# A gated MLP written out over eight chunks instead of looped, with the last layer's output summed and stored chunk by chunk

## The chip, the cores and the metric

The kernel runs on one core of one Trainium2 chip. The metric is the device time of one execution in microseconds (us), as the median of several runs. The core has five engines with queues of their own: TensorE (PE, with weight loads shown apart as PEld), VectorE (DVE), ScalarE (ACT), GpSimd (POOL) and SyncE (SP), which here only issues transfers.

## The reference, cut to what matters

One transformer block on an input of 4 sequences of 1024 tokens, width 128. An attention with 16 heads comes first, then a small network of two layers; each of the two does a local attention and a gated MLP. The end of it, as the reference writes it:

```
# inside each of the two layers (x: batch 4, 1024 tokens, 128 features; HID = 341)
h = shift_token(x)
h = layernorm(h) * lg + lb
h = h @ w1 + b1                      # 128 -> 2 * 341
a, g = split(h)
h = a * gelu(g)
x = x + h @ w2 + b2                  # 341 -> 128
# after both layers, in the outer block
x = x_before + gb * ffn(...)         # gb: one factor for each feature and sequence
```

## The kernel before

Features lie on the 128 partitions and tokens along the row. `m.X` holds the residual stream (128 x 4096), `m.Z` the stream inside the network, whose upper 64 partitions are shifted by one token; so every step that adds to `m.Z` is two instructions, one for each 64 partitions. Tokens are worked in chunks of `CH` = 512, so there are 8 chunks, two for each sequence.

The program is a chain of stages: weights and modulation, layer norm 1, attention, layer norm 2, then twice (local attention, layer norm 3, `add_mlp`), then `add_output`. Between stages stands a barrier over all engines (`semaphores`, L39 and L40): nothing of a stage starts before the one ahead of it has ended everywhere.

`add_mlp` (L1360 to L1446) works on a chunk n in these steps, each engine in the order written in its own block, with semaphores between them:

- PE `hidden(n)`: for each of three parts j of the 341 hidden features (128, 128 and 85 wide) and for each of g and a, three matmuls over 512 columns (L1389, L1390, L1391; the inputs are split in a high and a low half), so 18 matmuls. They write the six PSUM banks `bank`. A bank is written again only when `u_ready` says that part j of the chunk before has been gated.
- ACT `gelus(n)`: `gl` from g (L1415), three instructions.
- DVE `gate(n)`: `u` = (a + bias) * `gl` (L1428), three instructions.
- PE `down(n)`: three f32 matmuls (each shown as two records) from `u` into one of two banks `y_ps` (L1397).
- DVE `add_to_z(n)`: two instructions that add `y_ps` and a bias to `m.Z` (L1436).

The stage is a loop of `B` = 4 turns over pairs of chunks on each engine (`Fori`), behind a first `hidden(0)`. PE's turn is `hidden(2b+1)`, `down(2b)`, `hidden(2b+2)`, `down(2b+1)`. In the last turn `hidden(2b+2)` is `hidden(8)`, a ninth chunk: it reads chunk 0 again (the index is `(b + 1) & (B - 1)`), ACT and DVE gate it as well, and nobody uses the result. `down(n)` waits until `m.Z` has been given chunk n - 1.

`add_output` is a stage of its own: for each of four sequences DVE does `m.X` += factor * `m.Z` in two instructions of 64x1024 (L1461), and SP then stores 512 KB of `m.X` (L1468); at the end SP waits for all stores.

Of the kernel before, what the change touches and what calls it, by code (L numbers as in the profile page):

```python
# [8 lines left out]
ALU = mybir.AluOpType  # L9
# [4 lines left out]
P = 128  # L14
B, S, D = 4, 1024, 128
# [3 lines left out]
CH = 512  # L19
DEPTH = 2  # L20
# [3 lines left out]
NHID = -(-HID // P)  # L24
# [3 lines left out]
ZW = S + 4  # L28

@contextmanager  # L30
def semaphores(nc, suffix=""):

    held = []

    def sem(name):
        held.append(nc.alloc_semaphore(name=name + suffix))
        return held[-1]
    yield sem
    nc.clear_and_free_semaphores(held)  # L39
    nc.all_engine_barrier()  # L40
# [1316 lines left out]
                normalise(1, i)  # L1357


def add_mlp(nc, m, layer):  # L1360

    with ExitStack() as ctx:
        sb = lambda n, s, d=F32: ctx.enter_context(nc.sbuf_tensor(f"{n}_m{layer}", s, d))
        ps = lambda n: ctx.enter_context(nc.psum_tensor(f"{n}_m{layer}", [P, CH], F32))
        sem = ctx.enter_context(semaphores(nc, f"_m{layer}"))
        w = m.layers[layer]
        wh, wl, w2 = w.w1h, w.w1l, w.w2
        gl = sb("gl", [P, NHID, CH])
        u = sb("u", [P, 2, NHID, CH])
        bank = [ps(f"b{k}") for k in range(2 * NHID)]  # L1370
        y_ps = [ps(f"y{k}") for k in range(2)]
        g_ready, a_ready, gelu_done, u_ready, y_ready, z_done = (
            sem("g_ready"), sem("a_ready"), sem("gelu_done"), sem("u_ready"), sem("y_ready"), sem("mz_done"))
        ms = [min(P, HID - P * j) for j in range(NHID)]
        block = ctx.enter_context(nc.Block())

        @block.tensor
        def _(pe):
            def hidden(n, half, b, first):

                xh = m.HH[:, bass.ds(2 * b + half, 1), :].rearrange("p a w -> p (a w)")
                xl = m.HL[:, bass.ds(2 * b + half, 1), :].rearrange("p a w -> p (a w)")
                for j in range(NHID):
                    for k, sm_ in ((1, g_ready), (0, a_ready)):
                        w = slice(HID * k + P * j, HID * k + P * j + ms[j])
                        out = bank[2 * j + k][0:ms[j], :]
                        if not first:
                            pe.wait_ge(u_ready, NHID * n + j + 1 - NHID)
                        pe.matmul(out, wh[:, w], xh, start=True, stop=False)  # L1389
                        pe.matmul(out, wh[:, w], xl, start=False, stop=False)  # L1390
                        pe.matmul(out, wl[:, w], xh, start=False, stop=True).then_inc(sm_, 1)  # L1391

            def down(n, half):
                pe.wait_ge(z_done, 2 * n + 2)
                for j in range(NHID):
                    pe.wait_ge(u_ready, NHID * n + j + 1)
                    mm = pe.matmul(y_ps[half][:, :], w2[0:ms[j], j, :], u[0:ms[j], half, j, :], start=(j == 0), stop=(j == NHID - 1))  # L1397
                mm.then_inc(y_ready, 1)

            hidden(0, 0, 0, True)  # L1400
            with pe.Fori(0, B) as b:

                hidden(2 * b + 1, 1, b, False)
                down(2 * b, 0)
                hidden(2 * b + 2, 0, (b + 1) & (B - 1), False)
                down(2 * b + 1, 1)

        @block.scalar
        def _(act):
            def gelus(n, first):  # L1410
                for j in range(NHID):
                    act.wait_ge(g_ready, NHID * n + j + 1)
                    if not first:
                        act.wait_ge(u_ready, NHID * n + j + 1 - NHID)
                    act.activation(gl[0:ms[j], j, :], bank[2 * j + 1][0:ms[j], :], ACT.Gelu,  # L1415
                                   bias=m.b1[0:ms[j], layer, 1, j:j + 1]).then_inc(gelu_done, 1)
            gelus(0, True)
            with act.Fori(0, B) as b:
                gelus(2 * b + 1, False)
                gelus(2 * b + 2, False)  # L1420

        @block.vector
        def _(dve):
            def gate(n, half):
                for j in range(NHID):
                    dve.wait_ge(gelu_done, NHID * n + j + 1)
                    dve.wait_ge(a_ready, NHID * n + j + 1)
                    dve.scalar_tensor_tensor(out=u[0:ms[j], half, j, :], in0=bank[2 * j][0:ms[j], :],  # L1428
                                             scalar=m.b1[0:ms[j], layer, 0, j:j + 1], in1=gl[0:ms[j], j, :],
                                             op0=ALU.add, op1=ALU.mult).then_inc(u_ready, 1)  # L1430

            def add_to_z(n, half, b):
                dve.wait_ge(y_ready, n + 1)
                for lo, o in ((0, 0), (64, 1)):
                    z = m.Z[lo:lo + 64, bass.ds(ZW * b + CH * half + o, CH)]
                    dve.scalar_tensor_tensor(out=z, in0=y_ps[half][lo:lo + 64, :], scalar=m.vecs[lo:lo + 64, 3 + 3 * layer:4 + 3 * layer],  # L1436
                                             in1=z, op0=ALU.add, op1=ALU.add).then_inc(z_done, 1)

            dve.sem_inc(z_done, 2)
            gate(0, 0)  # L1440
            with dve.Fori(0, B) as b:
                gate(2 * b + 1, 1)
                add_to_z(2 * b, 0, b)
                dve.wait_ge(y_ready, 2 * b + 1)
                gate(2 * b + 2, 0)
                add_to_z(2 * b + 1, 1, b)  # L1446


def add_output(nc, m, out):

    with ExitStack() as ctx:  # L1451
        sem = ctx.enter_context(semaphores(nc))
        summed, stored = sem("o_summed"), sem("o_stored")
        block = ctx.enter_context(nc.Block())

        @block.vector
        def _(dve):
            for b in range(B):
                for rows, o in ((slice(0, 64), 0), (slice(64, P), 1)):
                    x = m.X[rows, S * b:S * b + S]  # L1460
                    dve.scalar_tensor_tensor(out=x, in0=m.Z[rows, ZW * b + o:ZW * b + o + S], scalar=m.mod[rows, 5, b:b + 1],  # L1461
                                             in1=x, op0=ALU.mult, op1=ALU.add).then_inc(summed, 1)

        @block.sync
        def _(sp):
            for b in range(B):
                sp.wait_ge(summed, 2 * b + 2)
                sp.dma_start(out[:, S * b:S * b + S], m.X[:, S * b:S * b + S]).then_inc(stored, 16)  # L1468
            sp.wait_ge(stored, 16 * B)


def host_constants():
# [41 lines left out]
def build(nc, i, scratch, dinv, out):  # L1514
    with ExitStack() as ctx:
        sb = lambda n, s, d=F32: ctx.enter_context(nc.sbuf_tensor(n, s, d))
        m = Mem()
# [22 lines left out]
        with ExitStack() as ffn:  # L1540
            m.Z = ffn.enter_context(nc.sbuf_tensor("Z", [P, (B + 1) * ZW], F32))
            m.Z3 = m.Z[:, 0:B * ZW].rearrange("p (b w) -> p b w", b=B)
            m.layers = allocate_layers(nc, ffn)
            one = lambda k: (lambda n: m.vecs[:, k:k + 1])
            add_layernorm(nc, m, "ln2", lambda n: m.X[:, CH * n:CH * n + CH],
                          lambda n: m.mod[:, 4, n // 2:n // 2 + 1], lambda n: m.mod[:, 3, n // 2:n // 2 + 1], "Z", load_layers(m, i))
            for layer in range(DEPTH):
                add_local_attention(nc, m, layer)
                with ExitStack() as mlp:
                    m.HH = mlp.enter_context(nc.sbuf_tensor(f"HH{layer}", [P, 8, CH], F32R))  # L1550
                    m.HL = mlp.enter_context(nc.sbuf_tensor(f"HL{layer}", [P, 8, CH], F32R))
                    add_layernorm(nc, m, f"ln3{layer}",
                                  lambda n: m.Z[:, ZW * (n // 2) + CH * (n % 2):ZW * (n // 2) + CH * (n % 2) + CH],
                                  one(1 + 3 * layer), one(2 + 3 * layer), "split")
                    add_mlp(nc, m, layer)
            add_output(nc, m, out)


# [44 lines left out]
```

## Time and profile before

| | us |
|---|---|
| runs: median (lowest to highest of 3) | 2279.81 (2278.75 to 2279.95) |
| the profiled execution, its own time | 2277.82 |
| its span, first to last instruction | 2276.0 |
| PE busy (share of the span) | 2093.1 (92%) |
| DVE busy | 1758.9 (77%) |
| ACT busy | 1633.2 (72%) |
| POOL busy | 1003.0 (44%) |
| mean granted TensorE clock | 0.965 |

Times inside the execution are counted from the span's start. The two MLP stages run from 1786.35 to 1848.45 us and from 2199.14 to 2261.36 us; the output stage is what follows the second.

### The profile page before, as it was taken

What the parts mean: (1) busy time and instruction counts of PE and PEld (TensorE: products, weight loads), DVE (VectorE), ACT (ScalarE), POOL (GpSimd) and SP (SyncE); (2) the same over time, 40 slices, a digit from 0 to 9 for tenths busy, and PEclk for the clock granted to TensorE, in tenths of its full rate; (3) what the DMA queues carried; (4) which work ended last, traced back from release to release, by engine and by line L of the source; (5) the groups of instructions that cost most, each with busy time, mean ns of one, the idle gap of its engine ahead of it and who ended that gap; (6) DMA issues with size and microseconds to landing.
All of it is one profiled execution on the core that took longest, in us unless ns stands there. A gap on an engine that the chain in (4) does not pass through costs nothing. (4 is left out here: it accounts for less than half of the span.)

```text
span 2276.0 us, 42708 instructions
## 1 busy us (share of the span) xinstructions
PE 2093.1 (92%) x15799; PEld 1750.9 (77%) x15863; DVE 1758.9 (77%) x2965; ACT 1633.2 (72%) x4051; POOL 1003.0 (44%) x690
## 2 busy tenths in 40 slices
PE   5699999999999999999999995799998789999877
PEld 2599999999989999999999981577775457777634
DVE  3777777777787778777777874899995569999656
ACT  2477777777777777777777772599996349999832
POOL 3444444444444444444444444355552115555410
PEclk9799999999999999999999996799999899999989
DMA  5010001100011110011000012011110001111000
GB/s 180 20 18 15 11 15 27 23 16 15 15 20 24 17 15 15 15 27 23 15 12 15 20 29 102 19 32 32 30 29 13 0 14 30 30 29 34 18 1 37
DMA packets 96220, 59.91 MB, mean 26 GB/s; under 512 B 71202, under 2 KB 79820, under 8 KB 95444
## 3 DMA queue, kind: packets, MB, share of 16 engines
q1 hardware_dynamic: 96020, 57.25, 10.7%
q8 instruction: 125, 2.05, 0.5%
q14 instruction: 75, 0.61, 0.2%
HBM read 34.16 MB, written 6.55 MB: 18 GB/s over the span
## 5 line engine op out<-in xcount | busy, mean ns | idle before, releaser
L788 DVE TENSOR_TENSOR plA<-turned,phA 128x512 fp32r<-128x512 f32 (+3 forms) x512 | 285.2, 583 | 243.5 <-ACT phA L698 243.2
L846 POOL TENSOR_TENSOR qh<-qf,zero 128x512 fp32r<-128x512 f32 x130 | 135.1, 1039 | 619.5 <-DVE qf L748 619.5
L684 ACT ACTIVATE p32A<-scA,nm 128x896 f32<-128x896 f32 (+3 forms) x257 | 245.6, 956 | 223.5 <-DVE nm L775 222.7
L698 ACT ACTIVATE phA<-turned 128x512 fp32r<-128x512 f32 (+3 forms) x512 | 251.0, 516 | 70.3 <-PE turned L538 70.3
L775 DVE TENSOR_REDUCE nm<-scA 128x1 f32<-128x896 f32 (+3 forms) x257 | 261.2, 1016 | 9.2 <-PE scA L526 9.2
L538 PE MATMUL turned<-ident,p32A 128*128 128x128 f32 x1664 | 243.9, 275 | 0.0
L1151 ACT ACTIVATE pb_l<-s_ps_l,nm_l,r_l 128x128 f32<-128x128 f32 x512 | 228.6, 468 | 13.2 <-DVE nm_l L1294 11.0
L550 PE MATMUL po<-phA,vhl 128*128 128x256 f32 (+1 forms) x902 | 220.5, 282 | 0.0
L1339 POOL TENSOR_TENSOR pb_l<-pb_l,rs_l 128x512 f32<-128x512 f32 x128 | 160.3, 1252 | 128.8 <-DVE rs_l L1300 128.8
L551 PE MATMUL po<-plA,vhl 128*128 128x256 f32 (+1 forms) x902 | 213.5, 282 | 0.0
L538 PEld LDWEIGHTS turned<-ident,p32A 128*128 128x128 f32 x1664 | 181.4, 141 | 16.9 <-issue 16.9
L497 PE MATMUL scA<-kh,qh 128*128 128x512 f32 (+3 forms) x514 | 191.9, 373 | 1.1 <-ACT p32A L684 1.1
L1351 POOL TENSOR_TENSOR t_l<-qk_l,tab_of 128x512 f32<-128x512 f32 x64 | 83.2, 1300 | 238.3 <-DVE t_l L1275 152.2
L498 PE MATMUL scA<-kl,qh 128*128 128x512 f32 (+3 forms) x514 | 184.0, 358 | 0.0
L499 PE MATMUL scA<-kh,ql 128*128 128x512 f32 (+3 forms) x514 | 183.6, 357 | 0.0
L860 POOL TENSOR_TENSOR ot<-oh,rb 64x1024 f32<-64x1024 f32 x65 | 154.9, 2383 | 43.7 <-DMA rb<-denominators 42.1
L848 POOL TENSOR_TENSOR ql<-qf,qh 128x512 fp32r<-128x512 f32 x130 | 168.4, 1296 | 10.2
L551 PEld LDWEIGHTS po<-plA,vhl 128*128 128x128 f32 x902 | 172.9, 192 | 0.0
L550 PEld LDWEIGHTS po<-phA,vhl 128*128 128x128 f32 x902 | 172.2, 191 | 0.0
L1069 PE MATMUL s_ps_l<-kT_l,qT_l 64*64 64x128 f32 x2048 | 143.1, 280 | 24.0 <-issue 19.0
L854 POOL TENSOR_TENSOR oh<-oh,ol 64x1024 f32<-64x1024 f32 x65 | 155.3, 2390 | 15.3 <-ACT ol L705 10.3
L1069 PEld LDWEIGHTS s_ps_l<-kT_l,qT_l 64*64 64x64 f32 x2048 | 111.5, 135 | 35.6 <-issue 35.6
(215 smaller groups left out, 6272.4 us busy)
## 6 DMA issues: line engine op xcount, KB each, us to landing
rb<-denominators SPq DMA_DIRECT2D x64, 256.0 KB, 4.3
vs_l<-v_l SPq DMA_DIRECT2D x126, 128.0 KB, 2.3
split_weights<-whl SPq DMA_DIRECT2D x2, 2048.0 KB, 7.0
wts<-split_weights SPq DMA_DIRECT2D x10, 384.0 KB, 4.1
X<-in_xT_dram SPq DMA_DIRECT2D x1, 2048.0 KB
tab_of<-in_rot_dram SPq DMA_DIRECT2D x2, 1024.0 KB
out_dram<-X SPq DMA_DIRECT2D x4, 512.0 KB
w<-in_qkv_dram SPq DMA_DIRECT2D x1, 1536.0 KB, 7.5
```

Source lines behind the costliest of these rows:

```text
L497: pe.matmul(out, w_hi, x_hi, start=True, stop=False)
L498: pe.matmul(out, w_hi, x_lo, start=False, stop=False)
L499: return pe.matmul(out, w_lo, x_hi, start=False, stop=stop)
L538: mm = pe.transpose(turned[l][:, P * (at + j - j0):P * (at + j - j0) + P], src[:, P * j:P * j + P], m.ident[:, :])
L550: pe.matmul(po[:, to], w, ph[b][:, j, cols], start=(j == 0), stop=False)
L551: mm = pe.matmul(po[:, to], w, pl[b][:, j, cols], start=False, stop=(j == t + 1))
L684: act.activation(p32[s][u % 2][:, 0:w], sc[s][:, 0:w], ACT.Exp, bias=nm[:, s, u % 2:u % 2 + 1], accum_out=den[:, e, t:t + 1]).then_inc(exp ...
L698: act.activation(half_block(ph, t, j0, j1), src, ACT.Copy).then_inc(ph_ready, 1)
L775: dve.tensor_reduce(nm[:, s, u % 2:u % 2 + 1], sc[s][:, 0:w], AX.X, ALU.max, negate=True).then_inc(mx_ready[s], 1)
L788: dve.tensor_tensor(half_block(pl, t, j0, j1), src, half_block(ph, t, j0, j1).bitcast(F32), ALU.subtract).then_inc(pl_ready, 1)
L1069: mm = pe.matmul(s_ps[64 * win:64 * win + 64, e, P * q:P * q + P], qT[rows, q, 64 * win:64 * win + 64], kT[rows, q, P * x + 64 * win:P * x ...
L1151: ins = act.activation(pb[:, e, q, :], s_ps[:, e, P * q:P * q + P], ACT.Exp, bias=nm[:, e, q:q + 1], scale=r[:, t % X, h:h + 1], accum_out ...
```

## The change

`add_mlp` is written out over the eight chunks with constants in place of the loops: PE does `hidden(0)`, then for each n `hidden(n + 1)` where there is one, and `down(n)`. The ninth chunk is gone from all three engines. `down(n)` waits for `add_to_z(n - 2)` in place of `add_to_z(n - 1)`, and `gate(n)` for `down(n - 2)`.

`add_output` is gone. In the last layer DVE does a new step `finish(n)` right behind `add_to_z(n)`: it waits for that step's two instructions and adds factor * `m.Z` to `m.X` for the chunk, in two instructions of 64x512. SP stores each chunk (256 KB) when its two instructions are done, and waits for the eight stores at the end.

```
-def add_mlp(nc, m, layer):
+def add_mlp(nc, m, layer, out=None):
...
+        summed, stored = sem("summed"), sem("stored")
+        N = B * S // CH
...
-            def down(n, half):
-                pe.wait_ge(z_done, 2 * n + 2)
+            def down(n):
+                if n >= 2:
+                    pe.wait_ge(z_done, 2 * n - 2)
...
-            hidden(0, 0, 0, True)
-            with pe.Fori(0, B) as b:
-
-                hidden(2 * b + 1, 1, b, False)
-                down(2 * b, 0)
-                hidden(2 * b + 2, 0, (b + 1) & (B - 1), False)
-                down(2 * b + 1, 1)
+            hidden(0)
+            for n in range(N):
+                if n + 1 < N:
+                    hidden(n + 1)
+                down(n)
...
-            gelus(0, True)
-            with act.Fori(0, B) as b:
-                gelus(2 * b + 1, False)
-                gelus(2 * b + 2, False)
...
+                    if n >= 2:
+                        dve.wait_ge(y_ready, n - 1)
...
-            dve.sem_inc(z_done, 2)
-            gate(0, 0)
-            with dve.Fori(0, B) as b:
-                gate(2 * b + 1, 1)
-                add_to_z(2 * b, 0, b)
-                dve.wait_ge(y_ready, 2 * b + 1)
-                gate(2 * b + 2, 0)
-                add_to_z(2 * b + 1, 1, b)
-
-
-def add_output(nc, m, out):
...
-                    x = m.X[rows, S * b:S * b + S]
-                    dve.scalar_tensor_tensor(out=x, in0=m.Z[rows, ZW * b + o:ZW * b + o + S], scalar=m.mod[rows, 5, b:b + 1],
-                                             in1=x, op0=ALU.mult, op1=ALU.add).then_inc(summed, 1)
...
+            def finish(n):
+
+                dve.wait_ge(z_done, 2 * n + 2)
+                b, x = n // 2, slice(CH * n, CH * n + CH)
                 for rows, o in ((slice(0, 64), 0), (slice(64, P), 1)):
...
+                    z = m.Z[rows, ZW * b + CH * (n % 2) + o:ZW * b + CH * (n % 2) + o + CH]
+                    dve.scalar_tensor_tensor(out=m.X[rows, x], in0=z, scalar=m.mod[rows, 5, b:b + 1], in1=m.X[rows, x],
+                                             op0=ALU.mult, op1=ALU.add).then_inc(summed, 1)
+
+            gate(0)
+            for n in range(N):
+                if n + 1 < N:
+                    gate(n + 1)
+                add_to_z(n)
+                if out is not None:
+                    finish(n)
+
+        if out is not None:
+            @block.sync
+            def _(sp):
+                for n in range(N):
+                    x = slice(CH * n, CH * n + CH)
+                    sp.wait_ge(summed, 2 * n + 2)
+                    sp.dma_start(out[:, x], m.X[:, x]).then_inc(stored, 16)
+                sp.wait_ge(stored, 16 * N)
...
-                    add_mlp(nc, m, layer)
-            add_output(nc, m, out)
+                    add_mlp(nc, m, layer, out if layer == DEPTH - 1 else None)
```

## Rows read from the trace of the kernel before

**Rows 1.** Stretches of the two MLP stages: busy us (records) by engine, granted clock

```profile
core 0: us, PE busy (x) PEld busy (x) DVE busy (x) ACT busy (x) POOL busy (x), PEclk, DMA share, GB/s
1786.35:1792.38 6.03, 6.03 (x19) 4.59 (x20) 1.50 (x2) 3.12 (x4) 0.00 (x0) 0.68 0.01 1
1792.38:1847.50 55.12, 54.39 (x193) 34.28 (x191) 29.84 (x40) 16.68 (x25) 0.00 (x0) 1.00 0.00 0
2205.28:2259.70 54.42, 54.41 (x193) 34.28 (x191) 29.25 (x39) 16.68 (x25) 0.00 (x0) 1.00 0.00 0
```

**Rows 2.** Timeline of PE in the second MLP: start us, us, what

```profile
2205.28 0.39 PE L1389 MATMUL b_m<-HH,w1h_of 128*128 x1
...
2209.49 2.74 PE L1397 MATMUL y_m<-u_m,w_of 128*128 128x512 f32 x6
...
2245.56 0.80 PE L1389 MATMUL b_m<-HH,w1h_of 128*128 x1
...
2250.17 2.74 PE L1397 MATMUL y_m<-u_m,w_of 128*128 128x512 f32 x6
2252.34 0.80 PE L1389 MATMUL b_m<-HH,w1h_of 128*128 x1
2252.98 0.39 PE L1390 MATMUL b_m<-HL,w1h_of 128*128 x1
...
2256.95 2.74 PE L1397 MATMUL y_m<-u_m,w_of 128*128 128x512 f32 x6
```

**Rows 3.** Timeline of DVE, end of the second MLP and the output stage

```profile
2246.27 1.53 DVE L1436 SCALAR_TENSOR_TENSOR Z<-y_m,vecs,Z 64x512 f32 x2 [1.87 <-PE y_m L1397]
2247.84 0.75 DVE L1428 SCALAR_TENSOR_TENSOR u_m<-b_m,b,gl_m 128x512 f32<-128x512 f32 x1
...
2253.05 1.53 DVE L1436 SCALAR_TENSOR_TENSOR Z<-y_m,vecs,Z 64x512 f32 x2 [1.87 <-PE y_m L1397]
...
2259.83 1.53 DVE L1436 SCALAR_TENSOR_TENSOR Z<-y_m,vecs,Z 64x512 f32 x2 [1.87 <-PE y_m L1397]
2262.11 10.47 DVE L1461 SCALAR_TENSOR_TENSOR X<-Z,mod,X 64x1024 f32<-64x1024 f32 x8 [0.75 <-PEq L40]
```

**Rows 4.** Timeline of PE and DVE at the end of the first MLP

```profile
1844.04 2.74 PE L1397 MATMUL y_m<-u_m,w_of 128*128 128x512 f32 x6
...
1846.92 1.53 DVE L1436 SCALAR_TENSOR_TENSOR Z<-y_m,vecs,Z 64x512 f32 x2 [1.87 <-PE y_m L1397]
...
1849.34 0.48 DVE L1317 MEMSET vs_l<- 64x512 f32 x1 [0.88 <-PEq L40]
```

**Rows 5.** Lines L1461 and L1436: duration in ns (min/median/max), first and last start

```profile
L1461 DVE SCALAR_TENSOR_TENSOR X<-Z,mod,X x8: 1276/1280/1284, 2262.1 to 2271.3; 64x1024 f32<-64x1024 f32 x8
...
L1436 DVE SCALAR_TENSOR_TENSOR Z<-y_m,vecs,Z x32: 742/752/760, 1799.5 to 2260.6; 64x512 f32 x32
```

**Rows 6.** SP's last store and SP's release by it

```profile
L1468 SPq DMA_DIRECT2D out_dram<-X x4: 332/341/368, 2264.7 to 2272.6; - x4
...
L1451 SPq COMPARE_BRANCH  x1: 33/33/33, 2275.2 to 2275.2; - x1
```

**Rows 7.** Stretches of half a microsecond while the last store's data moves

```profile
2273.00:2273.50 0.50, 0.00 (x0) 0.00 (x0) 0.00 (x0) 0.00 (x0) 0.00 (x0) 0.50 0.18 74
2273.50:2274.00 0.50, 0.00 (x0) 0.00 (x0) 0.00 (x0) 0.00 (x0) 0.00 (x0) 0.50 0.99 401
2274.00:2274.50 0.50, 0.00 (x0) 0.00 (x0) 0.00 (x0) 0.00 (x0) 0.00 (x0) 0.50 1.00 410
2274.50:2275.00 0.50, 0.00 (x0) 0.00 (x0) 0.00 (x0) 0.00 (x0) 0.00 (x0) 0.50 0.41 164
```

**Rows 8.** Instruction fetch, second MLP (2199 to 2262): packets, MB; then the whole run

```profile
q14 instruction: 1, 0.01, 0.0%
...
span 2276.0 us, 42708 instructions
...
q8 instruction: 125, 2.05, 0.5%
q14 instruction: 75, 0.61, 0.2%
```

**Rows 9.** A stretch of the second local attention, whose code has no loop

```profile
1900.00:1950.00 50.00, 47.81 (x557) 39.51 (x562) 49.02 (x84) 49.47 (x145) 27.80 (x23) 1.00 0.14 32
```

**Rows 10.** Waits, 2211.66 to 2259.7 us: us in total, times, longest

```profile
ACT gl_m L1415 <- PE b_m L1391: 33.0, 21, 3.4
DVE Z L1436 <- PE y_m L1397: 13.1, 7, 1.9
DVE u_m L1428 <- ACT gl_m L1415: 7.7, 14, 0.6
PEld y_m L1397 <- issue: 5.0, 21, 0.2
```

More of the change, by code:

```diff
@@ L1378, in _, with hidden @@
         def _(pe):
-            def hidden(n, half, b, first):
-                xh = m.HH[:, bass.ds(2 * b + half, 1), :].rearrange("p a w -> p (a w)")
-                xl = m.HL[:, bass.ds(2 * b + half, 1), :].rearrange("p a w -> p (a w)")
+            def hidden(n):
+                xh, xl = m.HH[:, n, :], m.HL[:, n, :]
                 for j in range(NHID):
@@ L1385, in hidden @@
                         w = slice(HID * k + P * j, HID * k + P * j + ms[j])
-                        out = bank[2 * j + k][0:ms[j], :]
-                        if not first:
+                        out_ps = bank[2 * j + k][0:ms[j], :]
+                        if n >= 1:
                             pe.wait_ge(u_ready, NHID * n + j + 1 - NHID)
-                        pe.matmul(out, wh[:, w], xh, start=True, stop=False)
-                        pe.matmul(out, wh[:, w], xl, start=False, stop=False)
-                        pe.matmul(out, wl[:, w], xh, start=False, stop=True).then_inc(sm_, 1)
-            def down(n, half):
-                pe.wait_ge(z_done, 2 * n + 2)
+                        pe.matmul(out_ps, wh[:, w], xh, start=True, stop=False)
+                        pe.matmul(out_ps, wh[:, w], xl, start=False, stop=False)
+                        pe.matmul(out_ps, wl[:, w], xh, start=False, stop=True).then_inc(sm_, 1)
+            def down(n):
+                if n >= 2:
+                    pe.wait_ge(z_done, 2 * n - 2)
                 for j in range(NHID):
                     pe.wait_ge(u_ready, NHID * n + j + 1)
-                    mm = pe.matmul(y_ps[half][:, :], w2[0:ms[j], j, :], u[0:ms[j], half, j, :], start=(j == 0), stop=(j == NHID - 1))
+                    mm = pe.matmul(y_ps[n % 2][:, :], w2[0:ms[j], j, :], u[0:ms[j], n % 2, j, :], start=(j == 0), stop=(j == NHID - 1))
                 mm.then_inc(y_ready, 1)
-            hidden(0, 0, 0, True)
-            with pe.Fori(0, B) as b:
-                hidden(2 * b + 1, 1, b, False)
-                down(2 * b, 0)
-                hidden(2 * b + 2, 0, (b + 1) & (B - 1), False)
-                down(2 * b + 1, 1)
+            hidden(0)
[3 more added lines that the diff above has]
+                down(n)
         @block.scalar
         def _(act):
-            def gelus(n, first):
+            for n in range(N):
                 for j in range(NHID):
                     act.wait_ge(g_ready, NHID * n + j + 1)
-                    if not first:
+                    if n >= 1:
                         act.wait_ge(u_ready, NHID * n + j + 1 - NHID)
@@ L1416, in gelus, with gate @@
                                    bias=m.b1[0:ms[j], layer, 1, j:j + 1]).then_inc(gelu_done, 1)
-            gelus(0, True)
-            with act.Fori(0, B) as b:
-                gelus(2 * b + 1, False)
-                gelus(2 * b + 2, False)
         @block.vector
         def _(dve):
-            def gate(n, half):
+            def gate(n):
                 for j in range(NHID):
@@ L1427, in gate, with add_to_z @@
                     dve.wait_ge(a_ready, NHID * n + j + 1)
-                    dve.scalar_tensor_tensor(out=u[0:ms[j], half, j, :], in0=bank[2 * j][0:ms[j], :],
+                    if n >= 2:
+                        dve.wait_ge(y_ready, n - 1)
+                    dve.scalar_tensor_tensor(out=u[0:ms[j], n % 2, j, :], in0=bank[2 * j][0:ms[j], :],
                                              scalar=m.b1[0:ms[j], layer, 0, j:j + 1], in1=gl[0:ms[j], j, :],
                                              op0=ALU.add, op1=ALU.mult).then_inc(u_ready, 1)
-            def add_to_z(n, half, b):
+            def add_to_z(n):
@@ L1433, in add_to_z @@
                 dve.wait_ge(y_ready, n + 1)
-                for lo, o in ((0, 0), (64, 1)):
-                    z = m.Z[lo:lo + 64, bass.ds(ZW * b + CH * half + o, CH)]
-                    dve.scalar_tensor_tensor(out=z, in0=y_ps[half][lo:lo + 64, :], scalar=m.vecs[lo:lo + 64, 3 + 3 * layer:4 + 3 * layer],
+                b, half = n // 2, n % 2
+                for rows, o in ((slice(0, 64), 0), (slice(64, P), 1)):
+                    z = m.Z[rows, ZW * b + CH * half + o:ZW * b + CH * half + o + CH]
+                    dve.scalar_tensor_tensor(out=z, in0=y_ps[half][rows, :], scalar=m.vecs[rows, 3 + 3 * layer:4 + 3 * layer],
@@ L1437, in add_to_z @@
                                              in1=z, op0=ALU.add, op1=ALU.add).then_inc(z_done, 1)
-            dve.sem_inc(z_done, 2)
-            gate(0, 0)
-            with dve.Fori(0, B) as b:
-                gate(2 * b + 1, 1)
-                add_to_z(2 * b, 0, b)
-                dve.wait_ge(y_ready, 2 * b + 1)
-                gate(2 * b + 2, 0)
-                add_to_z(2 * b + 1, 1, b)
-def add_output(nc, m, out):
[L1451 to L1458, printed above, removed]
-                for rows, o in ((slice(0, 64), 0), (slice(64, P), 1)):
-                    x = m.X[rows, S * b:S * b + S]
-                    dve.scalar_tensor_tensor(out=x, in0=m.Z[rows, ZW * b + o:ZW * b + o + S], scalar=m.mod[rows, 5, b:b + 1],
-                                             in1=x, op0=ALU.mult, op1=ALU.add).then_inc(summed, 1)
[L1464 to L1469, printed above, removed]
@@ new lines, in _ @@
+            gate(0)
[8 more added lines that the diff above has]
+            def _(sp):
+                for n in range(N):
+                    x = slice(CH * n, CH * n + CH)
+                    sp.wait_ge(summed, 2 * n + 2)
+                    sp.dma_start(out[:, x], m.X[:, x]).then_inc(stored, 16)
+                sp.wait_ge(stored, 16 * N)
```

## The prediction, made before the change was run

> **What bounds the kernel now.** I read the page's shares first: PE is busy for 92% of the span. That is an average over stages between barriers, so I went to the stages that the change touches. The stretches [rows 1] show both MLPs: in the second, PE is busy for 54.41 of 54.42 us at full clock, while DVE has 29.25 and ACT 16.68. The list of waits [rows 10] agrees: ACT and DVE wait for PE's results, and the only waits on PE's side are gaps of 0.2 us in its weight loads, which lie under the matmuls. So PE alone sets the pace of an MLP stage. Then comes the timeline of DVE behind the last chunk [rows 3]: 0.75 us of barrier, 10.47 us of output sums with only DVE at work, and a store that lands behind them [rows 6]. There DVE and then the last transfer set the end.
>
> PE's period: `down(6)` starts at 2250.17 and `down(7)` at 2256.95, so 6.78 us for a chunk [rows 2]. Its `hidden` part, read where no f32 matmul stands ahead, is 2209.49 - 2205.28 = 4.21 us for 18 matmuls, 0.234 each. The rest, 2.57 us, is `down`.
>
> **The ninth chunk, twice.** PE works on it from 2252.34 on, between `down(6)` and `down(7)` [rows 2]. Without it `down(7)` follows `down(6)` directly: 2250.17 + 2.57 = 2252.74 in place of 2256.95, so 4.21 us earlier. Its operands are there: the gates of chunk 7 are done some time before (next part). From the start of `down(7)` to the start of `add_to_z(7)` it is 2259.83 - 2256.95 = 2.88 us [rows 2, 3].
> In the first MLP nothing but `add_to_z(7)` stands between that and the barrier [rows 4]: 1844.04 + 2.88 = 1846.92, then 1.53 us, then 0.88 us to the next stage. `add_to_z(6)` is over by then even with the earlier start (4.21 us earlier is 1842.71, and that step begins 6.78 before 1846.92, at 1840.14, and takes 1.54). So the first MLP gives **4.21 us**. What comes after it starts from a barrier and shifts as a whole. Bounds: 0 if the next stage waited for something else, but its first DVE record is released by the barrier; 4.21 is taken.
>
> **The new step in DVE's queue.** `finish(n)` is two instructions of 64x512 from SBUF to SBUF. The trace has no such shape. From above there is the same instruction at 64x512 with one operand in PSUM, 752 ns; from below half of the same instruction at 64x1024, 640 ns [rows 5]. I take 752, which has the same length, so 1.53 us for the pair as in `add_to_z`. Its wait for DVE's own last result I price like the step from `add_to_z(5)` to the next gate, 2247.84 - 2247.80 = 0.04 us [rows 3].
> Queued behind it on DVE are the gates of chunk n + 2, and behind those PE's `hidden` and `down`. The case of chunk 7: `add_to_z(5)` ends at 2247.80, `finish(5)` at 2249.37, and the three gates at 2250.16, 2250.94 and 2251.72. In the steady state PE wants the first bank back when the next `hidden` starts, 2252.34 [rows 2], which leaves 2.18 us; the second and third banks are wanted 6 and 12 matmuls later, with more room. `down(7)` at 2252.74 finds the last gate done 1.0 us before and the first 2.6 us before. DVE's load becomes 3 x 0.75 + 1.53 + 1.57 = 5.35 us of the 6.78. So in chunks 0 to 5 `finish` costs **nothing**, covered by PE; the cover ends when DVE's load reaches PE's period, with a pair of 1.57 + 1.43 = 3.0 us. ACT's gelus wait for the same gates and are not needed sooner: they start 1.4 us after the `hidden` that they read.
>
> **The end of the second MLP.** In after: `add_to_z(6)` 2253.05 to 2254.58 as now; `finish(6)` to 2256.15, which holds up `add_to_z(7)` from 2252.74 + 2.88 = 2255.62 to 2256.19; that ends at 2257.72 and `finish(7)` at 2259.29. Before, the last DVE instruction ended at 2262.11 + 10.47 = 2272.58 [rows 3]. The gain is **13.29 us**. Its terms: ninth chunk 4.21, output sums 10.47, barrier between the stages 0.75, less 0.57 for the hold-up and 1.57 for `finish(7)`. With the lower price of 640 ns the gain is 0.45 us larger (two instructions in each of `finish(6)` and `finish(7)`, 0.11 each).
>
> **The last store.** SP issues it at 2272.6 and is released at 2275.2 [rows 6]. The data moves for some 1.3 us of this at about 400 GB/s [rows 7]. The last store is now half the size; with rows of 2 KB instead of 4 KB it could run slower. At the same rate it moves in 0.65 us, so the gain is **0.65 us**; the low bound is 0. The first seven stores lie under the MLP, where the transfer engines are idle (share 0.00 in [rows 1]); the seventh is issued some 3 us before the last and is through in 2.6.
>
> **Waits that change.** `down(n)` waiting for `add_to_z(n - 2)` buys nothing in chunks 1 to 6: the step it waited for ended at 2247.80 and `down(6)` started at 2250.17 [rows 2, 3]. It does matter in one place: with the old wait `down(7)` would be held for `add_to_z(6)`, 2254.58. `gate(n)` waits for `down(n - 2)`, which `add_to_z(n - 2)` ahead of it in DVE's queue has awaited already. The register arithmetic of the loops goes too; with PE busy without a gap it is worth nothing.
>
> **The code is longer.** Four turns of a loop become straight code. During the whole second MLP one packet of instructions arrives, of 125 larger ones over the run (2.05 MB, 16 KB each) [rows 8]. The local attention is straight code with 557 + 562 PE records in 50 us, 22 for each us, and its PE is busy for 47.81 us [rows 9]; the MLP has 193 + 191 in 54.4 us, 7 for each us [rows 1]. Fetching that keeps up with the one keeps up with the other: 0. The Trainium skill (Runtime: NRT & Kernel Launch, Instruction fetch mechanics) says that fetching runs ahead in sequence in blocks of 16 KiB, mostly hidden, and that a taken branch out of the window held stalls until its target is fetched. By that rule the loops could be the costly side and writing them out would give more; the trace shows no such stall at the backward branches, as the period across them is the same 6.78 us, so the sum is the same by the one and by the other.
>
> **The sum.** 4.21 + 13.29 + 0.65 = 18.15 us. The profiled execution took 2277.82 us, 1.82 beside its span of 2276.0; it would be a span of 2257.85 and 2259.67 us. The median of the runs lies 1.99 above the profiled one: **2261.7 us**, 0.8% less. Changes of under 0.2%, 4.6 us, count as none.
>
> **The rivals.**
> (a) The ninth chunks are free and only the end shrinks, 18.15 - 8.42 = 9.7 us, so 2270.1. For it: ninth chunks lie in the shadow if DVE or ACT ends the stage. Against it: `add_to_z(7)` waits 1.87 us for PE [rows 3]. 3%.
> (b) Fetching the longer code stalls PE. A store of 512 KB takes 2.6 us from issue to landing [rows 6]; take that for one block not there in time. The run fetched 125 + 75 packets for 42708 instructions, some 210 each, so the 384 PE records of an MLP (192 matmuls and as many weight loads) are two packets: 2 x 2 x 2.6 = 10.4 us lost at most, so 2272.1. Against it: the pace that fetching keeps up with in [rows 9]. 3%.
> (c) The other side: `finish` makes the gates late, and PE waits for each chunk. A pair of p us loses p - 3.0 in each of seven chunks, and p - 1.57 in each of the last two steps. That cancels 18.15 us from 9p = 18.15 + 21 + 3.14 on, so p = 4.7 us, 2.35 for one instruction of 64x512, where 64x1024 took 1.28 while stores were reading the same tile [rows 5, 6]. Beyond that the kernel is slower; at twice that row, 2.56 each and p = 5.12, the loss is 7 x 2.12 + 2 x 3.55 = 21.9 us and the time 2283.6. 3%.
> (d) No change within 0.2%: (b) and (c) in part together with a shift in the stages between. 2%.
> Forecast: 89%. Around it the parts that I can't see add up to: `finish` at 640 ns (0.45 down), the store's 0.65 (up), and the scatter of the runs, 1.2 us wide, with stages that are not touched drifting about as much. Range 2258.7 to 2264.7. (a) and (b) lie outside it. Faster: 0.95; same: 0.02; slower: 0.03.
>
> **What would show it.** Two MLP stages with 8 x 18 matmul records of `hidden` in place of 9 x 18, and PE without idle time until the end; `down(7)` 2.57 us after `down(6)` in both; the last `finish` over 9.1 us after the start of `down(6)`; gates 0.5 to 1.6 us later in their chunk but no wait of PE for DVE; the last store released 1.9 to 2.6 us after its issue; one to six packets of instructions in each MLP. Wrong would be: PE idle inside the MLP; `finish` pairs longer than 1.6 us; a stage elsewhere that lengthens by more than 1 us.

## The result and the profile after

The changed kernel takes 2259.39 us (median of 4 runs, 2258.70 to 2260.88), the kernel before 2279.28 (median of 4, 2275.84 to 2279.95). The ratio is 0.9917, with a 95% interval from 0.9899 to 0.9934: 0.8% faster. Run once more on another chip it was 0.9926 (0.9912 to 0.9939). Forecast were 2261.7 us and 0.8%.

The profiled execution of the changed kernel took 2258.70 us, its span is 2256.9; that is 19.1 less than the span of before, where the sum said 18.15. First the stretches of the second MLP, busy us (records) by engine, then clock, transfer share and GB/s. They answer to [rows 1]:

```profile
core 0: us, PE busy (x) PEld busy (x) DVE busy (x) ACT busy (x) POOL busy (x), PEclk, DMA share, GB/s
2200.15:2247.50 47.35, 47.35 (x169) 30.15 (x168) 33.38 (x46) 14.62 (x22) 0.00 (x0) 1.00 0.09 34
```

PE has no gap until its last matmul, at full clock; DVE is busier by the new steps and still has some 30% of this stretch to spare. PE's timeline answers to [rows 2]:

```profile
2200.15 0.40 PE L1390 MATMUL b_m<-HH,w1h_of 128*128 128x512 f32 x1
...
2204.35 2.74 PE L1399 MATMUL y_m<-u_m,w_of 128*128 128x512 f32 x6
...
2238.25 2.74 PE L1399 MATMUL y_m<-u_m,w_of 128*128 128x512 f32 x6
...
2245.03 5.32 PE L1399 MATMUL y_m<-u_m,w_of 128*128 128x512 f32 x12
```

The period is 2245.03 - 2238.25 = 6.78 us, as before. The last line is the change: twelve records in one, `down(6)` and `down(7)` with nothing between them. The instruction packets of the two MLP stages, which answer to [rows 8], are three in the first (1780 to 1843 us) and one in the second (2193 to 2257 us), within the one to six of the prediction. Those of the first:

```profile
q8 instruction: 1, 0.02, 0.1%
q14 instruction: 2, 0.02, 0.1%
```

DVE's timeline, which answers to [rows 3] and shows one steady chunk first:

```profile
2213.91 1.54 DVE L1435 SCALAR_TENSOR_TENSOR Z<-y_m,vecs,Z 64x512 f32<-64x512 f32 x2 [1.59 <-PE y_m L1399]
2215.49 1.53 DVE L1444 SCALAR_TENSOR_TENSOR X<-Z,mod,X 64x512 f32<-64x512 f32 x2
2217.05 2.06 DVE L1426 SCALAR_TENSOR_TENSOR u_m<-b_m,b,gl_m 128x512 f32<-128x512 f32 x3
...
2247.81 1.53 DVE L1435 SCALAR_TENSOR_TENSOR Z<-y_m,vecs,Z 64x512 f32<-64x512 f32 x2 [1.59 <-PE y_m L1399]
2249.38 1.53 DVE L1444 SCALAR_TENSOR_TENSOR X<-Z,mod,X 64x512 f32<-64x512 f32 x2
2250.94 1.53 DVE L1435 SCALAR_TENSOR_TENSOR Z<-y_m,vecs,Z 64x512 f32<-64x512 f32 x2
2252.51 1.53 DVE L1444 SCALAR_TENSOR_TENSOR X<-Z,mod,X 64x512 f32<-64x512 f32 x2
```

In a chunk DVE works 5.20 us in one piece (2213.91 to 2219.11) and then waits 1.59 us for PE. At the end it doesn't wait any more: four pairs in a row, without an idle time in brackets. The end of the stage is DVE's. The end of the first MLP, which has no `finish` and answers to [rows 4]:

```profile
1835.84 5.32 PE L1399 MATMUL y_m<-u_m,w_of 128*128 128x512 f32 x12
...
1841.19 1.53 DVE L1435 SCALAR_TENSOR_TENSOR Z<-y_m,vecs,Z 64x512 f32<-64x512 f32 x2 [1.05 <-PE y_m L1399]
...
1843.61 0.48 DVE L1317 MEMSET vs_l<- 64x512 f32 x1 [0.88 <-PEq L40]
```

The new step's line and the stores' line, duration in ns (min/median/max), first and last start, answer to [rows 5] and [rows 6]:

```profile
L1444 DVE SCALAR_TENSOR_TENSOR X<-Z,mod,X x16: 743/748/753, 2208.7 to 2253.3; 64x512 f32<-64x512 f32 x16
```

```profile
L1461 SPq DMA_DIRECT2D out_dram<-X x8: 332/332/359, 2210.3 to 2254.1; - x8
...
DMA to landing us min/median/max: 2.0/2.0/2.0
```

To find where the rest of the difference lies I cut every profile at four marks: the first matmul of the first MLP, the first DVE record of the second local attention, the first matmul of the second MLP, the end of the last DVE sum of the output. The cuts are differences of such timeline rows, in us:

| profile of | first MLP starts | first MLP to next stage | local attention 2 and norm | second MLP to last sum | behind it | span |
|---|---|---|---|---|---|---|
| before | 1786.35 | 62.99 | 349.80 | 73.44 | 3.42 | 2276.0 |
| before, once more | 1785.40 | 63.48 | 350.34 | 73.48 | 3.40 | 2276.1 |
| changed | 1785.16 | 58.45 | 350.38 | 60.05 | 2.86 | 2256.9 |
| changed, once more | 1786.46 | 58.93 | 351.38 | 60.06 | 2.87 | 2259.7 |
| separate output | 1791.06 | 58.96 | 351.40 | 69.19 | 3.49 | 2274.1 |
| ninth chunk back | 1793.88 | 62.78 | 349.75 | 63.68 | 2.91 | 2273.0 |
| loop of eight | 1791.56 | 60.32 | 349.04 | 71.02 | 3.46 | 2275.4 |
| old wait | 1786.19 | 62.36 | 350.54 | 63.31 | 2.90 | 2265.3 |
| one more pair | 1788.10 | 58.50 | 350.41 | 61.56 | 2.93 | 2261.5 |
| two more pairs | 1783.77 | 58.85 | 351.41 | 71.30 | 3.77 | 2269.1 |
| GpSimd prepares | 1787.28 | 59.26 | 349.73 | 58.69 | 2.94 | 2257.9 |
| GpSimd, once more | 1785.89 | 58.56 | 350.52 | 58.21 | 2.92 | 2256.1 |
| last in halves | 1788.55 | 59.22 | 347.25 | 58.00 | 2.58 | 2255.6 |

Between the first two profiles the changed kernel gains 1.19 ahead of the first MLP, 4.54 in it, loses 0.58 in the second local attention, gains 13.39 and 0.56 at the end: 19.10. The first and the third lie in stages whose code is the same; the rows of the table show how far these scatter. The second pair of profiles gives the same sum for the changed stages, 4.55 + 13.42 + 0.53 = 18.50 against 18.49, but other signs and sizes outside of them: a first MLP that starts 1.06 later and a second local attention that takes 1.04 longer.

### The profile page after: what moved, and what is told of

Same layout as the page of the kernel before. It is cut to its first block and busy times, and to the rows that moved or that the text cites. A ratio compares the mean times of both kernels' runs of the same rounds, so it can differ in the third digit from the quotient of the medians.

```text
span 2256.9 us, 42348 instructions
## 1 busy us (share of the span) xinstructions
PE 2101.5 (93%) x15827; PEld 1746.2 (77%) x15827; DVE 1755.0 (78%) x2967; ACT 1630.1 (72%) x4045; POOL 1004.3 (44%) x690
```

## Experiments

The theory: PE's matmuls set the pace inside an MLP, so the ninth chunk costs its 4.2 us and the new step nothing; behind PE's last matmul DVE's queue and the last store are the path. The rivals: the ninth chunk was hidden; the loops or the longer code cost time themselves; the new step costs PE time.

**The same kernels once more.** No edit.

> The changed kernel once more, unedited, on the chip that runs the three other kernels of this set. Theory (the gain is made in the two MLP stages and at the end, and all the rest of a difference is scatter of stages that the edit doesn't touch): the MLP stages and the end take the same as in its first profile within 0.6 us each (58.45, and 60.05 + 2.86), while the first MLP starts anywhere between 1785 and 1794 us, and the ratio to the kernel before is 0.992. Rival (the edit also moved the stages ahead of it): the first MLP starts at 1785 again and always ahead of the kernel before's on the same chip.

> The kernel before once more, unedited, for one profile on another chip or at another time. Theory (stages that the edit doesn't touch scatter by some us from profile to profile): its MLP stages and end take the same within 0.6 us (62.99, and 73.44 + 3.42), while the first MLP starts anywhere between 1784 and 1794 us. Rival (the kernel before has a fixed start of its first MLP at 1786.4): the same again.

The changed kernel gave 2261.49 us against 2278.05 (ratio 0.9926, 0.9912 to 0.9939). In both kernels the first MLP came back within 0.5 us, the second up to the last sum within 0.04 and what is behind it within 0.02. The start of the first MLP was 1.30 later than in the first profile of the changed kernel and 0.95 earlier for the kernel before. So the 1.19 us ahead of the first MLP are no effect of the edit, as far as two profiles of each can say. The prediction had named a stage elsewhere that lengthens by more than 1 us as a sign of being wrong, and in this pair the second local attention does, by 1.04 (351.38 for 350.34; 0.58 in the first pair). Over all profiles it takes 349.04 to 350.34 in the three with loops and 347.25 to 351.41 in the ten without, so the ranges overlap. Whether a small effect of the edit lies in it stays open.

**Written out, with the output stage of before.**

```
-                    add_mlp(nc, m, layer, out if layer == DEPTH - 1 else None)
+                    add_mlp(nc, m, layer)
+            add_output(nc, m, out)
```

> The MLP written out over eight chunks as in the changed kernel, but the output stage of the kernel before kept behind it (four sums of 64x1024 pairs and four stores of 512 KB). Theory (PE sets the pace inside the MLP, DVE and the store behind it): against the changed kernel it loses the output sums 10.47, a barrier 0.75 and some 0.56 of the last store, and gets back 0.57 + 1.57 of the two finish steps: + 9.6 us, about 2269. First MLP as in the changed kernel (58.4 us to the next stage's first DVE record). Rival (the step inside the chunks costs PE time in each chunk, so that its gain is smaller than that): less than 9.6 apart, and PE's period shorter here than 6.78.

It took 2273.70 us (ratio 0.9961, 0.9946 to 0.9975; the kernel before took 2282.58 on this chip). Against the changed kernel the second MLP with the output is 69.19 - 60.05 = 9.14 us longer and what is behind it 0.63: 9.77 for the expected 9.6. The median is more than 9.6 above the changed kernel's of 2259.39: in this profile the first MLP starts at 1791.06, 5.90 later, and the second local attention takes 1.02 longer. The chip alone doesn't explain it, as the kernel with the old wait, run on the same one, starts its first MLP at 1786.19. DVE's timeline at its end:

```profile
2255.28 1.53 DVE L1435 SCALAR_TENSOR_TENSOR Z<-y_m,vecs,Z 64x512 f32<-64x512 f32 x2 [1.77 <-PE y_m L1399]
2257.85 1.53 DVE L1435 SCALAR_TENSOR_TENSOR Z<-y_m,vecs,Z 64x512 f32<-64x512 f32 x2 [1.04 <-PE y_m L1399]
2260.14 10.47 DVE L1477 SCALAR_TENSOR_TENSOR X<-Z,mod,X 64x1024 f32<-64x1024 f32 x8 [0.76 <-PEq L40]
```

Here DVE still waits 1.04 us for `down(7)` between the two pairs, where the changed kernel has the pair of `finish(6)` and no wait: the hold-up of about half a microsecond that the prediction subtracts.

**The ninth chunk put back.**

```
-                if n + 1 < N:
-                    hidden(n + 1)
+                hidden(n + 1)
                 down(n)
```
and the same for the gelus and the gates, with chunk 8 reading chunk 0.

> The changed kernel with the ninth chunk put back, written out as the other eight: hidden(8), its gelus and its gates, in both layers. Theory (the ninth chunk lies on PE's path): + 4.2 us in the first MLP; + 3.6 in the second, where part of it hides finish(6); together + 7.8, about 2267. Rival (the ninth chunk lay in the shadow of DVE or ACT): no difference, about 2259.4. Rival (the loops themselves cost): less than 7.8 apart here, and the rest to be found in the run that keeps the loops.

2273.41 us (ratio 0.9958, 0.9941 to 0.9974). First MLP 62.78 - 58.45 = 4.33 longer, second 63.68 - 60.05 = 3.63: 7.96 for 7.8. Of the 4.33 some 0.1 lies at the start of the stage, where the clock rose one matmul later. The median seemed to say 14, but 8.7 us of it lie ahead of the first MLP (1793.88 for 1785.16). The ninth chunk lies on PE's path, and its cost doesn't hang on the loops: here it is written out.

**Loops kept, eight chunks.**

```
-            with pe.Fori(0, B) as b:
+            with pe.Fori(0, B - 1) as b:
...
+            hidden(2 * B - 1, 1, B - 1, False)
+            down(2 * B - 2, 0)
+            down(2 * B - 1, 1)
```

> The kernel before with three turns of its loops, and chunk 7 written out behind them without a ninth chunk; old waits and output stage kept. Theory: down(7) would start 4.21 us earlier but is now held by the old wait for add_to_z(6), so only some 2.25 us are gained in each MLP: - 4.5 us against the kernel before, about 2274.8. Rival (the loops themselves cost PE time): the chunks of the written out kernels have a shorter period than the 6.78 us of this one. Rival (ninth chunk free): no change.

2279.93 us against 2282.58 (ratio 0.9993, 0.9983 to 1.0002), which the medians can't tell from no change. The stages do: 62.99 - 60.32 = 2.67 and 73.44 - 71.02 = 2.42 us less, for 2.25 each. PE's timeline at the end of the second MLP:

```profile
2245.16 2.74 PE L1397 MATMUL y_m<-u_m,w_of 128*128 128x512 f32 x6
...
2251.94 2.74 PE L1397 MATMUL y_m<-u_m,w_of 128*128 128x512 f32 x6
...
2256.30 2.84 PE L1397 MATMUL y_m<-u_m,w_of 128*128 128x512 f32 x6 [1.63 <-DVE Z L1440]
```

The period from `down(5)`, the last in the loop, to `down(6)` behind it is 2251.94 - 2245.16 = 6.78 us. Inside the loops it is the same: in the kernel before, seven periods with three backward branches between them take 2256.95 - 2209.49 = 47.46 us [rows 2], and in the changed kernel six take 2245.03 - 2204.35 = 40.68, both 6.78 each. So neither the backward branches nor the longer code cost PE time. The Trainium skill (Runtime: NRT & Kernel Launch, Instruction fetch mechanics) says that a taken branch out of the window held stalls. No such stall shows at these branches. And `down(7)` waits 1.63 us for `add_to_z(6)`: dropping the chunk alone gets a bit over half of its price.

One small cost of the loops does show, in DVE's timeline of this kernel, at `add_to_z(5)` in the loop and `add_to_z(6)` behind it:

```profile
2248.04 1.53 DVE L1440 SCALAR_TENSOR_TENSOR Z<-y_m,vecs,Z 64x512 f32 x2 [1.87 <-PE y_m L1397]
...
2254.72 1.53 DVE L1440 SCALAR_TENSOR_TENSOR Z<-y_m,vecs,Z 64x512 f32<-64x512 f32 x2 [1.76 <-PE y_m L1397]
```

From the start of `down` to the start of `add_to_z` it is 2248.04 - 2245.16 = 2.88 us in the loop, as in the kernel before, and 2254.72 - 2251.94 = 2.78 behind it, as in the changed kernel (2247.81 - 2245.03). Inside the stage nobody waits for this 0.10 us, but the last `add_to_z` stands on the path. Which instruction of the loop it is, no run shows.

**The old wait in the changed kernel.**

```
-                if n >= 2:
-                    pe.wait_ge(z_done, 2 * n - 2)
+                if n >= 1:
+                    pe.wait_ge(z_done, 2 * n)
```

> The changed kernel with the old wait of down(n) for add_to_z(n - 1). Theory: nothing in chunks 1 to 6, where that step ends over 2 us before down(n) starts; down(7) is held until add_to_z(6) is done: + 1.9 us in the first MLP and + 1.3 in the second (there 0.6 of it is hidden under finish(6)), together + 3.2, about 2262.6. Rival (the looser wait buys nothing anywhere): no difference.

2267.07 us (ratio 0.9936, 0.992 to 0.9953). The first MLP is 62.36 - 58.45 = 3.91 us longer and the second 3.26: 7.2, more than twice the expected 3.2. PE's timeline in the first, and DVE's `add_to_z(7)`:

```profile
1837.19 2.74 PE L1399 MATMUL y_m<-u_m,w_of 128*128 128x512 f32 x6
...
1841.55 4.54 PE L1399 MATMUL y_m<-u_m,w_of 128*128 128x512 f32 x6 [1.63 <-DVE Z L1435]
...
1846.13 1.53 DVE L1435 SCALAR_TENSOR_TENSOR Z<-y_m,vecs,Z 64x512 f32<-64x512 f32 x2 [4.63 <-PE y_m L1399]
```

The wait is the 1.63 us of the kernel above. But the six records behind it take 4.54 us instead of 2.74. The stretches around it and of `down(7)`, with the granted clock as the column behind POOL:

```profile
1841.00:1841.50 0.50, 0.00 (x0) 0.00 (x0) 0.50 (x1) 0.00 (x0) 0.00 (x0) 1.00 0.00 0
1841.50:1842.00 0.50, 0.45 (x1) 0.30 (x2) 0.00 (x0) 0.00 (x0) 0.00 (x0) 0.97 0.00 0
1842.00:1842.50 0.50, 0.50 (x2) 0.30 (x1) 0.00 (x0) 0.00 (x0) 0.00 (x0) 0.50 0.00 0
...
1841.55:1846.10 4.55, 4.54 (x6) 1.63 (x6) 0.00 (x0) 0.00 (x0) 0.00 (x0) 0.62 0.00 0
```

The clock was 1.00 (2.4 GHz) while PE stood idle, and fell to 0.50 (1.2 GHz) just behind the restart. The same in the second MLP (clock 0.63 over `down(7)`). In the loop of eight the same wait of 1.63 us was not followed by it; its stretch:

```profile
1846.58:1849.40 2.82, 2.82 (x6) 1.06 (x6) 0.00 (x0) 0.00 (x0) 0.00 (x0) 1.00 0.00 0
```

The 3.91 us of the first MLP are three parts. `down(7)` starts 1841.55 - 1837.19 = 4.36 us behind `down(6)`, where without the wait it is 2.57: 1.79 for the wait. From there to `add_to_z(7)` it is 1846.13 - 1841.55 = 4.58 us instead of 2.78: 1.80 for the clock. The other 0.32 lie ahead of `down(6)`, where the clock rose later at the start of the stage. So the wait cost as much again by the clock, in one kernel and not in the other. In the kernel with two more pairs (below) PE waits 1.1 to 1.2 us five times in the second MLP and the clock stays at 1.00. Why it fell in the one is open.

**One and two more pairs behind `finish`.**

```
+                for _ in range(k):    # k = 1 or 2
+                    for rows, o in ((slice(0, 64), 0), (slice(64, P), 1)):
+                        dve.scalar_tensor_tensor(out=spare[rows, _, :], in0=z, scalar=m.mod[rows, 5, b:b + 1], in1=z,
+                                                 op0=ALU.mult, op1=ALU.add)
```
with `z` set as in `finish`; `spare` has two slots in both runs.

> The changed kernel with one more pair of 64x512 sums behind each finish step, into a spare tile. DVE's work for a chunk was 5.20 us from one add_to_z to the end of the gates, of 6.78; it becomes 6.76. Theory (the step costs nothing until DVE's work reaches PE's period): nothing in chunks 0 to 5, then 1.57 us because add_to_z(7) stands behind the extra pair of chunk 6; the extra pair of chunk 7 lies under the last store. Second MLP and end 60.05 + 1.6 = 61.6 us. Rival (the step already costs PE time): a period over 6.78 and 1 us or more lost in each chunk.

> Two more pairs behind each finish step. DVE's work for a chunk becomes 5.20 + 2 x 1.56 = 8.32 us, over PE's 6.78. Theory: DVE now sets the pace, period 8.3, with PE waiting for gates: from the first add_to_z to the last sum 6 x 8.32 + 6.2 + 3.1 = 59.2 us in place of 46.9, so + 12.3 us and the second MLP 72.4. Rival (the slack is larger than I read): well under that.

One run each: 2263.53 and 2270.88 us. With one pair more the second MLP takes 61.56 us for the forecast 61.6; with two, 71.30 for 72.4, as the period came out at 8.15 and not 8.32. Behind the last sum it is 3.77 us there instead of 2.9, since DVE's last two extra pairs take 3.03 us and end later than the store lands. DVE's timeline of a chunk, with one pair:

```profile
2230.48 1.54 DVE L1436 SCALAR_TENSOR_TENSOR Z<-y_m,vecs,Z 64x512 f32<-64x512 f32 x2
2232.05 1.53 DVE L1445 SCALAR_TENSOR_TENSOR X<-Z,mod,X 64x512 f32<-64x512 f32 x2
2233.61 1.51 DVE L1450 SCALAR_TENSOR_TENSOR spare_m<-Z,mod 64x512 f32<-64x512 f32 x2
2235.14 2.06 DVE L1427 SCALAR_TENSOR_TENSOR u_m<-b_m,b,gl_m 128x512 f32<-128x512 f32 x3
2237.26 1.54 DVE L1436 SCALAR_TENSOR_TENSOR Z<-y_m,vecs,Z 64x512 f32<-64x512 f32 x2
```

and with two:

```profile
2223.46 1.52 DVE L1436 SCALAR_TENSOR_TENSOR Z<-y_m,vecs,Z 64x512 f32<-64x512 f32 x2
...
2231.61 1.52 DVE L1436 SCALAR_TENSOR_TENSOR Z<-y_m,vecs,Z 64x512 f32<-64x512 f32 x2
```

With one, DVE works without a pause and the period is still 6.78 (2237.26 - 2230.48): a pair of 3.08 in `finish`'s place costs PE nothing. With two it is 8.15 us and DVE's own; now PE waits, as its rows in the list of waits of that kernel say:

```profile
PEld b_m L1391 <- DVE u_m L1427: 7.7, 4, 1.9
...
PE b_m L1391 <- DVE u_m L1427: 4.4, 4, 1.1
```

This is the prediction's rival (c) made real, and it starts where DVE's work reaches PE's period.

**GpSimd prepares the output.** In the last layer the idle GpSimd makes X += factor * (Z + bias) ahead of time; DVE does one pair behind each `down`, and in that layer `down(n)` waits for this pair of chunk n - 2. Cut to the main lines:

```
+                        pool.tensor_scalar(z, z, m.vecs[rows, 3 + 3 * layer:4 + 3 * layer], m.mod[rows, 5, b:b + 1],
+                                           ALU.add, ALU.mult).then_inc(scaled, 1)
+                        pool.wait_ge(scaled, 2 * n + k + 1)
+                        pool.tensor_tensor(m.X[rows, x], m.X[rows, x], z, ALU.add).then_inc(prepared, 1)
...
-                add_to_z(n)
-                if out is not None:
-                    finish(n)
+                if out is None:
+                    add_to_z(n)
+                else:
+                    add_to_x(n)
```

> The changed kernel, but in the last layer the part of the output that doesn't need this chunk's down product is made ahead by the idle GpSimd: X += factor * (Z + bias), two instructions for each 64 partitions; DVE then does one pair X += factor * y in place of add_to_z and finish. Theory (at the very end DVE's chain of four pairs is the path): behind the last down product only one pair is left, so the last sum ends 1.53 us after it is ready: 2.1 us less in the second MLP (57.9 in place of 60.05), the rest the same. Rival (GpSimd and DVE slow each other down, or GpSimd's four instructions take over 6.78 us for a chunk and DVE waits for them): no gain, or a loss of some us in each chunk.

> The kernel with GpSimd preparing the output, once more, beside the next one. From the first run: from the start of down(7) to the end of the last sum 2.88 + 1.53 = 4.4 us, where the changed kernel takes 6.5; from the second MLP's first matmul to the last sum 58 to 58.7 us, by when the clock rises at its start.

2258.95 and 2258.59 us (ratio both times 0.9916, 0.9903 to 0.993). From the start of `down(6)` to the end of the last sum it takes 2253.18 - 2246.22 = 6.96 us in the second of these, 2254.04 - 2245.03 = 9.01 in the changed kernel: 2.05 less, as forecast. The end of DVE's timeline:

```profile
2249.07 1.53 DVE L1454 SCALAR_TENSOR_TENSOR X<-y_m,mod,X 64x512 f32<-64x512 f32 x2 [1.84 <-PE y_m L1400]
2251.65 1.53 DVE L1454 SCALAR_TENSOR_TENSOR X<-y_m,mod,X 64x512 f32<-64x512 f32 x2 [1.05 <-PE y_m L1400]
```

The stage as a whole got 1.36 and 1.84 shorter; the rest was lost at its start, where the clock stayed at 0.50 for up to three matmuls more. GpSimd's four instructions take some 4.3 us for a chunk, and DVE's keep their 0.75 us beside them, so DVE isn't slowed here.

**The last chunk in halves.** As that, with `down`, sum and store of the last chunk in two halves of 256 columns. Cut to the lines that set the sizes:

```
-                sp.wait_ge(stored, 16 * N)
+                sp.wait_ge(stored, 16 * (N + 1))
...
+        parts = lambda n: [slice(0, CH)] if out is None or n < N - 1 else [slice(0, CH // 2), slice(CH // 2, CH)]
+        y_of = lambda n, k: bank[0] if k else y_ps[n % 2]
```

> As that kernel, and in the last chunk of the last layer the down product, the sum and the store are done in two halves of 256 columns, the second in a PSUM bank of its own. Theory (behind the last matmul stand one pair of sums and a store, and both shrink with their size): a pair of 64x256 by the length that two sizes show, 748 ns at 512 and 1280 at 1024, is 0.48 each, so 0.96 in place of 1.53; the store of 128 KB moves in 0.33 less: 0.9 us less than with GpSimd alone, 0.04% and not to be seen in the medians, but in the last stretch of the profile. Rival (fixed costs eat it: more weight loads on PE, two stores in a row on SP): no gain or a loss.

2257.99 us (ratio 0.9913, 0.9898 to 0.9928). From `down(6)`, at 2246.58, to the last sum, 2253.02, it takes 6.44 us, 0.52 less, and 2.58 behind it instead of 2.92: 0.86 for the forecast 0.9. This is the best of the kernels by its last stretch and by its median, but the intervals of it, of the GpSimd kernel and of the changed kernel overlap.

## Why the prediction was right

- **The ninth chunk**, 4.21 us in each MLP: 4.33 where it was put back in the first MLP, 3.63 in the second. The first MLP gained 4.54 between the profiles. Some 0.23 of that is the clock at the start of the stage, where 8 matmuls in place of 9 ran at half rate (`down(6)` starts 50.68 us behind the stage's first matmul, for 50.91), and 0.1 the shorter way from `down(7)` to `add_to_z(7)`, 2.78 us instead of the 2.88 that the prediction took over from the loops.
- **The new step costs nothing in chunks 0 to 5**: right, PE 47.35 of 47.35 busy. Its price of 752 ns was 748, so the bound of 640 was not reached. The cover was sized a little short: three gates in a row take 2.06 us, not 2.25, so a chunk of DVE's work is 5.20 and not 5.35, and the run with one more pair shows 3.08 us still covered where the prediction drew the line at 3.0. The last gate of a chunk ends 0.3 us later, not 0.5.
- **The end of the second MLP**, 13.29 us: 13.39. The difference is the same 0.1. The output sums, the barrier and the hold-up are each in the runs (the last pairs stand back to back in the changed kernel, with 1.04 us of wait between them without `finish(6)`).
- **The last store**, 0.65: 0.56. It lands 2.0 us after its issue, where the one of twice the size took 2.6 [rows 6].
- **The longer code**: no period changed, so nothing, as said. That the register arithmetic of the loops is worth nothing was not quite right: something in the loops cost DVE the 0.1 us above, at the end of each MLP.
- **Waits that change**: that the looser wait matters only for `down(7)` was right, and so was the hold that it avoids: 1.84 us by the prediction, 1.79 in the runs (1.63 of it idle PE). What keeping the wait costs in all was not: 7.2 us for the 3.2 expected of that run, as the clock took as much again.
- **The sum**: 18.15 forecast, 18.49 for the two MLP stages and the end (4.54 + 13.39 + 0.56). The 0.34 between them are the clock's 0.23, twice the 0.10 of the loops, less 0.09 of the store. The medians are 19.9 us apart in the first comparison and 16.6 in the second; what they have over or under 18.5 is in stages of the same code. Ahead of the first MLP the profiles scatter from 1783.8 to 1793.9 us, where the prediction took 1.2 us for all scatter, from three runs. So the terms were right by their mechanism, but that the median came to lie within a range of 6 us was in part luck.

## What to carry to other kernels

Look for what the last turn of a software-pipelined loop prepares for nobody: on the engine that sets the pace it costs its full time, and taking it out pays in full only if the wait behind it, harmless in the steady state, is loosened too. Work of an epilogue that one engine does alone can be moved into the stage ahead for nothing as long as that engine's work for a chunk, queue included, stays under the pace-setter's period; at the very end it is back on the path and worth shortening. When the medians of different chips or hours are compared, cut the profiles at the stages' marks first: here the start of the first MLP alone differed by up to 10 us between profiles.

## What the runs showed of the hardware

- A wait of TensorE as short as 1.63 us, behind a stage at full clock, was followed by a fall to 1.2 GHz in both MLPs of one kernel (`down(7)` 4.54 us) and in neither of another (2.84 us). Five waits of 1.1 to 1.2 us in a third kernel were followed by none.
- A store of 256 KB from SP lands 2.0 us after its issue, one of 512 KB 2.6. The Trainium skill (DMA: Bandwidth & Descriptors, Anatomy of one DMA) gives 2.0 us and bytes / 436 GB/s for a transfer on GpSimd's path; an estimate from that is 2.6 and 3.2 us. The step between the sizes agrees, 0.6, while the fixed part is some 1.4 us for these stores from SP; the measurement decides.
- Back to back, VectorE's gates start 0.66 us apart though each record is 0.75 long: three take 2.06 us. The pairs of 64x512 sums don't overlap so (1.53 for two).
- A step of VectorE that waits for a matmul group started 0.10 us later inside a loop than written out (2.88 and 2.78 us from the group's start), in one and the same kernel.
